# Transposing the normalised residual of groups 1 to 5 through VectorE and DRAM instead of on TensorE

## The edit

For groups 1 to 5, VectorE transposes x1 in 32x32 blocks after the low part of hidden step 2, in the same slot in which TensorE transposed it before. SyncE stores the blocks to DRAM and loads them back with the block rows exchanged. In the next slot ScalarE copies the result to `x1T_hi` in two halves ahead of the exponentials, and VectorE subtracts in two halves ahead of the first normalisation. TensorE's transposes of these groups, and its wait for `x1T_lo` ahead of the scores, are gone; the wait ahead of the first up product stays. Groups 0, 6 and 7 are as before.

```diff
+        def x1_by_dma(g):
+            return 1 <= g <= groups - 3
...
+            def move_x1(g):
+                sp.wait_ge(x1_blocks_ready, g)
+                if g > 1:
+                    sp.wait_ge(x1T_loaded, 16 * QUARTERS * (g - 1))
+                    sp.wait_ge(x1T_lo, through(g - 1))
+                sp.dma_start(x1_dram, x1_blocks[:].rearrange("p q b c r -> p q (b c r)")).then_inc(
+                    x1_blocks_stored, 16)
+                sp.wait_ge(x1_blocks_stored, 16 * g)
+                for q in range(QUARTERS):
+                    sp.dma_start(x1T_raw[q * TILE:(q + 1) * TILE].rearrange("p i b c r -> p i (b c r)"),
+                                 x1_dram[:, q].rearrange("(i r) w -> r i w", r=TILE)).then_inc(x1T_loaded, 16)
...
                 if live(g_scores) and not blocks_by_pe(g_scores):
                     move_blocks(g_scores)
+                if x1_by_dma(t - LAG_ATTN):
+                    move_x1(t - LAG_ATTN)
...
-                if live(g + LAG_FF - LAG_ATTN):
+                if live(g + LAG_FF - LAG_ATTN) and not x1_by_dma(g + LAG_FF - LAG_ATTN):
                     transpose_x1(g + LAG_FF - LAG_ATTN)
...
             def transposed_x1_hi(g):
+                if x1_by_dma(g):
+                    act.wait_ge(x1T_loaded, 16 * QUARTERS * g)
+                    act.wait_ge(up_done[steps - 1], through(g - 1))
+                    for b in range(PAIR):
+                        e = act.activation(x1T[HI][:, :, b * P:(b + 1) * P].rearrange("p c (i r) -> p c i r", r=TILE),
+                                           x1T_raw[:, :, b].rearrange("p i c r -> p c i r"), ACT.Copy)
+                    e.then_inc(x1T_hi, 1)
+                    return
...
+                if x1_by_dma(g_ff):
+                    transposed_x1_hi(g_ff)
                 for half in range(2):
                     if live(g_scores) and t > 1:
                         exponentials(g_scores, 0, half)
...
+            def transpose_x1(g):
+                if g > 1:
+                    dve.wait_ge(x1_blocks_stored, 16 * (g - 1))
+                for b in range(PAIR):
+                    dve.wait_ge(x1_ready[b], through(g))
+                    e = dve.transpose(x1_blocks[:, :, b].rearrange("p q c r -> p c q r"), x1[:, g % 2, b, :])
+                e.then_inc(x1_blocks_ready, 1)
...
             def transposed_x1_lo(g):
                 dve.wait_ge(x1T_hi, through(g))
+                if x1_by_dma(g):
+                    for b in range(PAIR):
+                        e = dve.tensor_tensor(
+                            x1T[LO][:, :, b * P:(b + 1) * P].rearrange("p c (i r) -> p c i r", r=TILE),
+                            x1T_raw[:, :, b].rearrange("p i c r -> p c i r"),
+                            x1T[HI][:, :, b * P:(b + 1) * P].rearrange("p c (i r) -> p c i r", r=TILE).bitcast(F32),
+                            ALU.subtract)
+                    e.then_inc(x1T_lo, 1)
+                    return
...
                 if live(g_out) and g_out < last:
                     layer_norm(g_out, 0)
+                if x1_by_dma(g_ff):
+                    transposed_x1_lo(g_ff)
                 if live(g_scores) and t > 1:
                     for half in range(2):
                         normalise(g_scores, 0, half)
...
+                        if m == 2 and x1_by_dma(g_attn):
+                            transpose_x1(g_attn)
-                if live(g_attn) and t > 2:
+                if live(g_attn) and t > 2 and not x1_by_dma(g_attn):
                     transposed_x1_lo(g_attn)
```

More of the change, by code:

```diff
@@ L130, in build_layer @@
         x1 = sb("x1", [P, 2, PAIR, d])
+        x1_blocks = sb("x1_blocks", [P, QUARTERS, PAIR, kd, TILE])
+        x1T_raw = sb("x1T_raw", [P, QUARTERS, PAIR, kd, TILE])
         x1T = [sb(n, [P, kd, toks], F32R) for n in ("x1T_hi", "x1T_lo")]
@@ L204, in build_layer @@
         x1T_done, x1T_hi, x1T_lo = sem("x1T_done"), sem("x1T_hi"), sem("x1T_lo")
+        x1_blocks_ready, x1_blocks_stored, x1T_loaded = (
+            sem("x1_blocks_ready"), sem("x1_blocks_stored"), sem("x1T_loaded"))
         up_done = sems("up_done", steps)
@@ L257, in wide_scores, with x1_by_pe_through @@
             return ps_scores[:].rearrange("p (h q j r) -> p h q j r", q=2, j=QUARTERS, r=TILE)[:, :, part]
+        def x1_by_dma(g):
+            return 1 <= g <= groups - 3
+        def x1_by_pe_through(g):
+            return 1 + sum(not x1_by_dma(before) for before in range(g))
         def slot_contexts(g):
@@ L322, in build_layer @@
         probs_dram = nc.dram_tensor("probs_blocks", (PAIR, P, QUARTERS, HEADS * TILE), F32, kind="Internal").ap()
+        x1_dram = nc.dram_tensor("x1_blocks_dram", (P, QUARTERS, PAIR * kd * TILE), F32, kind="Internal").ap()
         block = ctx.enter_context(nc.Block())
@@ L535, in slot_program @@
                     pool.wait_ge(h_lo[lo_first(t)], through(g_ff))
-                    pool.wait_ge(x1T_done, through(g_ff))
+                    if x1_by_dma(g_ff):
+                        pool.wait_ge(x1_blocks_ready, g_ff)
+                    else:
+                        pool.wait_ge(x1T_done, x1_by_pe_through(g_ff))
                     pool.tensor_tensor(x1[:, g_ff % 2], x1[:, g_ff % 2], row(B2),
@@ L636, in scores @@
                     pe.wait_ge(scores_biased[b], through(g - 1))
-                if b == 0 and live(g + LAG_SCORES - LAG_FF):
+                if b == 0 and live(g + LAG_SCORES - LAG_FF) and not x1_by_dma(g + LAG_SCORES - LAG_FF):
                     pe.wait_ge(x1T_lo, through(g + LAG_SCORES - LAG_FF))
@@ L668, in wide_scores_of @@
                         pe.wait_ge(scores_biased[other], through(g - 1))
-                    if live(g + LAG_SCORES - LAG_FF):
+                    if live(g + LAG_SCORES - LAG_FF) and not x1_by_dma(g + LAG_SCORES - LAG_FF):
                         pe.wait_ge(x1T_lo, through(g + LAG_SCORES - LAG_FF))
@@ L902, in transposed_x1_hi @@
             def transposed_x1_hi(g):
-                act.wait_ge(x1T_done, through(g))
+                if x1_by_dma(g):
[6 more added lines that the diff above has]
+                    return
+                act.wait_ge(x1T_done, x1_by_pe_through(g))
                 act.activation(x1T[HI][:].rearrange("p c n -> p (c n)"), ps_att[0][:, 0:kd * toks],
```

## The program it belongs to

```
scores = einsum('bhqd,bhkd->bhqk', q, k) * scaling + attn_bias     # 8 heads of 48, d = 384
ctx = softmax(scores) @ v
x1 = rmsnorm(x + ctx @ wo + bo, alpha1, gamma1)
ff = silu(x1 @ w1 + b1) @ w2 + b2                                  # 384 -> 1536 -> 384
x2 = rmsnorm(x1 + ff, alpha2, gamma2)
out = layernorm(x + x2)
```

## The kernel as it stood

| what | value |
|---|---|
| time, median of 2 runs | 374.34 us (373.96 to 374.72) |
| profiled execution, time | 375.84 us |
| profiled execution, span of the slowest core | 374.1 us |
| TensorE (PE) busy | 360.9 us, 96% of the span |
| VectorE (DVE) busy | 261.2 us, 70% |
| ScalarE (ACT) busy | 210.9 us, 56% |
| GpSimd (POOL) busy | 119.7 us, 32% |
| mean granted TensorE clock of that core | 0.993 |
| TensorE's share of the chain that ended last | 89% |

### One profiled run, no edit

The page is one execution under the profiler, slowest core; times in us unless marked ns, Lnnn a source line. Parts: engine busy times, 40 slices in busy tenths (PEclk is TensorE's granted clock), DMA queues, the critical chain, the costliest instruction groups (busy, mean ns, idle before and its releaser), DMA issues.

```text
span 374.1 us, 7795 instructions; the slowest of 8 cores (371.5 to 374.1 us)
## 1 busy us (share of the span) xinstructions
PE 360.9 (96%) x3087; PEld 349.3 (93%) x3087; DVE 261.2 (70%) x445; ACT 210.9 (56%) x576; POOL 119.7 (32%) x139
## 2 busy tenths in 40 slices
PE   8899889999999999999999999999999999999992
PEld 5799788999999999999999999999999999999991
DVE  2669887595299916996289933999459983765725
ACT  4637885983448544673629634585347821833620
POOL 1001745642713134201622216135121352432502
PEclk9999999999999999999999999999999999999997
DMA  6858448328103390136501563041631460110201
GB/s 171 246 154 275 114 99 275 101 42 250 22 2 106 81 256 12 48 83 200 122 2 58 127 206 64 1 114 30 208 60 44 155 157 2 43 44 0 86 0 42
DMA packets 27092, 38.33 MB, mean 102 GB/s; under 512 B 2864, under 2 KB 23472, under 8 KB 27056
## 3 DMA queue, kind: packets, MB, share of 16 engines
q1 hardware_dynamic: 27056, 37.83, 36.8%
HBM read 25.24 MB, written 9.44 MB: 93 GB/s over the span
## 4 chain that ended last, share of the span: by engine, by line
PE 89%; ACT 3%; DVE 3%; DMA 2%; SPq 1%; issue 0%; POOL 0%; POOLq 0%; ACTq 0%
PE ps_work L562 29%; PE ps_rows L799 27%; PE ps_scores L562 9%; PE ps_rows L562 7%; PE ps_rows L745 6%; PE ps_scores L661 3%; PE ps_work L624 2%; DMA wk_s_raw<-in_wk 2%; PE ps_scores L685 2%; PE ps_work L628 2%; PE ps_scores L606 1%; ACT probs L920 1%; PE ps_scores L745 1%; SPq L414 1%; DVE neg_max L1139 1%; DVE probs L1136 1%
## 5 line engine op out<-in xcount | busy, mean ns | idle before, releaser
L1214 DVE TENSOR_TENSOR h_lo<-h_raw,h_hi 128x512 fp32r<-128x512 f32 x48 | 37.1, 783 | 46.6 <-ACT h_hi L978 46.5
L799 PE MATMUL ps_rows<-w_s_hi,h_lo 128*128 128x384 f32 x192 | 65.3, 340 | 0.3 <-issue 0.3
L799 PE MATMUL ps_rows<-w_s_hi,h_hi 128*128 128x384 f32 x192 | 64.6, 337 | 0.0
L799 PE MATMUL ps_rows<-w_s_lo,h_hi 128*128 128x384 f32 x192 | 64.6, 336 | 0.0
L562 PE MATMUL ps_work<-x1T_lo,w_s_hi 128*128 128x256 f32 x228 | 64.4, 283 | 0.0
L562 PE MATMUL ps_work<-x1T_hi,w_s_lo 128*128 128x256 f32 x228 | 64.4, 282 | 0.0
L562 PE MATMUL ps_work<-x1T_hi,w_s_hi 128*128 128x256 f32 x228 | 64.1, 281 | 0.0
L920 ACT ACTIVATE probs<-probs,neg_max 128x128 f32<-128x128 f32 x128 | 49.6, 391 | 21.3 <-DVE neg_max L1139 21.3
L973 ACT ACTIVATE h_raw<-ps_work,cols_s 128x256 f32<-128x256 f32 x76 | 31.9, 470 | 51.5 <-PE ps_work L562 49.0
L562 PEld LDWEIGHTS ps_work<-x1T_hi,w_s_lo 128*128 128x128 f32 x228 | 42.9, 188 | 0.2 <-ACT h_raw L973 0.2
L562 PEld LDWEIGHTS ps_work<-x1T_hi,w_s_hi 128*128 128x128 f32 x228 | 43.1, 189 | 0.0
(11 more groups left out here) (197 smaller groups left out, 949.2 us busy)
## 6 DMA issues: line engine op xcount, KB each, us to landing
probs_blocks<-probs SPq DMA_DIRECT2D x12, 512.0 KB, 3.6
probs<-probs_blocks SPq DMA_DIRECT2D x48, 128.0 KB, 4.0
w_s_raw<-in_w SPq DMA_DIRECT2D x6, 768.0 KB, 11.0
x_in<-in_x SPq DMA_DIRECT2D x8, 384.0 KB, 3.5
x_last<-in_x SPq DMA_DIRECT2D x8, 384.0 KB, 3.1
xT_raw<-in_xT SPq DMA_DIRECT2D x7, 384.0 KB, 3.7
qk_last<-qk_flat SPq DMA_DIRECT2D x42, 64.0 KB, 2.4
out<-y SPq DMA_DIRECT2D x7, 384.0 KB, 3.0
```

What stands on the lines that cost most here:

```text
L799: mm = pe.matmul(ps_rows[b][:, 0:d], h[sta][:, m % H_RING, at:at + P], w2_s[mov][:, 2 * m + j], start=(m == 0 and j == 0 and i == 0), stop ...
L1214: dve.tensor_tensor(h[LO][:, m % H_RING], h_raw[:, m % H_RING], h[HI][:, m % H_RING].bitcast(F32), ALU.subtract).then_inc(h_lo[m], 1)
```

## Measured

The edit cost 1.3% of the run time.

The changed kernel takes 379.63 us (median of 11 runs, 377.34 to 382.26) against 374.72 us before (10 runs): a ratio of 1.0131, 95% interval 1.0097 to 1.0164. The prediction was 375.0 us with 377.6 us as its upper bound. Ratios leave out slow runs, in which some cores show a clock of about 0.92 (390.51 us against 375.28 us for one kernel); two of the ten runs before are such.

A forecast was written before the change was run, and what follows sets the result against it. The prediction took TensorE, busy 96% of the span, to bound the kernel. From 374.3 us it took 3.3 us for the removed transposes and added a 4.0 us wait in slot 8: 375.0 us, range 372.4 to 377.6 us.

The forecast's parts named there:

- the gain in the steady slots: TensorE's chain: the six transposes of x1 take 0.66 us a group; five groups lose them, so 3.3 us leave the path.
- VectorE's cost there: Slots 4 to 7: two block transposes at 1.0 to 1.3 us and two subtractions of about 0.56 us each still fit.
- the wait for `x1T_lo` in slot 8: First up product of group 5: VectorE's subtraction brings `x1T_lo` to about 287.6 us, so TensorE waits 4.0 us.
- TensorE then waits 287.6 - 283.64 = 4.0 us, once: Slot 8, up product of group 5: a single 4.0 us wait, with no idle time later to win it back.
- The sum: Whole kernel: 374.3 - 3.3 + 4.0 = 375.0 us; what the transposes give, slot 8 takes.
- the new trip through DRAM: Storing and reloading the transposed blocks of x1: it has about 10 us and should be hidden.
- the 3.56 us of idle time read in slot 6: VectorE after hidden step 2: it idles 3.56 us at a time, where the two new block transposes were to run.
- The way to a slower end that was named: Subtractions on runs of 32 elements take twice the estimate: slots 4 to 7 overrun, slot 8 waits 1.1 us more, 378 us.

## Review

### Why the prediction was wrong

**The main cause.** The change makes TensorE wait in slot 8, the first slot without a projection, and behind the waits its clock falls to the 1.2 GHz level. The waits are 3.5 to 4.2 us a core; the half clock adds 1.7 to 3.0 us on seven cores and 6.5 us on the slowest one, where the matmuls of slot 8 took 17.0 us (5.11 + 5.79 + 6.07) instead of 10.5 (2.83 + 3.32 + 4.32). The removed transposes give back 0.66 us a slot. With both waits taken away and all else of the change kept, the kernel took 372.96 us, 0.6% less than before; as made, it took 379.63 us, 1.3% more.

**Right: the gain in the steady slots.** Five times 0.66 us were to leave the path. Slots 4 to 6 each went from 43.33 to 42.67 us; slot 7, the last of the five, gave less (below).

**Right: VectorE's cost there.** Two transposes at 1.0 to 1.3 us and two subtractions at about 1.1 us were estimated; each pair kept VectorE busy for 1.0 us, the first hidden low part of slot 6 came 0.9 us later, and no wait for it arose.

**Right: the wait for `x1T_lo` in slot 8.** It was put at 4.0 us, because the subtraction stands behind the scores, residuals and layer norm on VectorE. With the other wait of slot 8 taken away it measured 3.8 us on every core. In the changed kernel it shows as 2.0 to 3.4 us, since a wait ahead of it had already held TensorE back.

**The step that failed: "TensorE then waits 287.6 - 283.64 = 4.0 us, once".** The sum took this wait at its own length and as the only one. With both waits of slot 8 taken away the kernel took 372.96 us; with the late `x1T_lo` alone put back it took 378.87 us, so a wait of 3.8 us cost 5.9 us. A wait of 3.7 to 3.8 us put into the unchanged kernel at the same place cost 5.5 us, and the windows of 4 us behind it show mean clocks of 0.50 to 0.94. With 4.0 us replaced by 5.9 us the sum is 374.3 - 3.3 + 5.9 = 376.9 us, still within the range. The rest comes from a gain of 2.3 us where 3.3 was counted and from the second wait, which added 0.8 us by the medians (379.63 against 378.87 us) and 1.2 us by the ratios (1.0131 against 1.0099). In the Trainium skill, "TensorE: Matmul & The Clock Gate", Part 1, What's actually happening, two states are given, 1.2 GHz after idleness and 2.4 GHz when busy. In these two levels the traces agree: in windows of 1 us core 6 of the changed kernel stands at 0.50 from 275 to 285 us and at 1.00 from 292 us on, and values in between straddle a change.

**Missed: the wait for the blocks of the probabilities.** The prediction followed the new trip through DRAM, which is indeed hidden, but not the old one ahead of it. In slot 7 VectorE finishes a layer norm later into the slot, SyncE's store of y waits for it, and the move of the blocks stands behind that store; the contexts of slot 8 waited 0.2 to 1.8 us. With that move ahead of the store the wait was gone on every core. On the slowest core the clock fell behind this wait already and stood at 0.50 until after 284 us. With this wait alone left, the kernel took 377.34 us, 4.4 us over the kernel without either wait (372.96 us), though seven of its eight cores kept full clock in the profile. The prices of the two waits don't add up: the first one holds TensorE back, and the second is shorter by it.

**Missed: the slowest of eight cores sets the time.** In the changed kernel's profile (381.4 us) the median core of each die spans 375.0 and 375.4 us, and the slowest 379.6 us, at a mean clock of 0.979 against 0.987 to 0.991 on the others. Before (375.84 us), the cores lay between 371.5 and 374.1 us. The time lies 1.7 to 1.8 us above the slowest span, so even the median cores would have given some 377 us. Where only the wait for the blocks was left, in nine of ten executions the slowest core was one whose mean clock had fallen to 0.981 to 0.987, so a fall on one core in eight was nearly always paid.

**A smaller miss: slot 6 was taken for slot 7.** In slot 7 two VectorE operations of 0.56 and 0.47 us take 2.1 and 2.0 us in both kernels. There the 3.56 us of idle time read in slot 6 was not to be had ahead of the hidden low part that follows them, and TensorE waited 0.2 us for it. So slot 7 gave 0.24 us instead of 0.66 us even with both long waits away; about half of that difference isn't named by a wait. Slot 8 stayed 0.45 us longer, in part because its up products still started right behind `x1T_lo`. The gain left is 2.3 us, not 3.3.

**The way to a slower end that was named did not occur.** It had the subtractions take twice the estimate of 1.12 us a pair; a pair took 1.0 us.

### What to carry to other kernels

Before work is taken from the bounding engine, look at the slots that lack one of the steady stages: there the same order on the other engines meets an earlier need, and one wait there can cost more than all the steady slots save (here 5.9 us against 2.3). Price a wait of TensorE with the matmuls behind it at half clock, and on many cores by the worst core. In an in-order DMA queue, look at what stands ahead of a move, not only at what the move itself needs: putting one move ahead of a store that waited for late data took a whole wait away.

### What the runs showed of the hardware

What a wait costs does not follow from its length. The same wait of 3.7 to 3.8 us, added to the unchanged kernel, made slot 8 longer by 5.4 us on core 6 and by 6.8 us on core 3: the low clock lasted about 3 us on the one and about 7 us on the other, with TensorE busy all the while. In the changed kernel core 6 stood at 0.50 for 10 us behind a wait of 1.75 us.

Behind 3.8 us the clock fell on all sixteen cores of two profiles. Short waits lie close together: in the changed kernel it fell behind 1.75 us on core 6 and not behind 1.70 us on core 0; where only the wait for the blocks was left, it fell behind 1.96 us on core 3 and not on core 0, which waited 1.11 us twice. What decides in the short cases stays open.

VectorE slowed down beside GpSimd. Two operations that took 0.56 and 0.47 us in slot 6 took 2.09 and 2.00 us in slot 7, from 255.34 to 259.36 us, while GpSimd ran two additions of 768 columns. These are the rows of GpSimd on core 6 of the changed kernel (timeline):

```profile
254.85 2.16 POOL L532 TENSOR_TENSOR x_in<-x_in,rows 128x768 f32<-128x768 f32 x1
256.98 2.15 POOL L580 TENSOR_TENSOR x_last<-x_last,rows 128x768 f32<-128x768 f32 x1
```

Each VectorE operation ends within 0.5 us behind a GpSimd operation (257.43 behind 257.01, 259.36 behind 259.13). The Trainium skill, "SBUF — State Buffer", section SBUF: two separate sides, says that the two engines share a pair of ports, which a VectorE operation with two inputs in SBUF or in a two-port mode and a GpSimd operation hold for a whole instruction, whichever came first. The rows of the addition `x<-x,rows` agree; in which mode the other operation ran no row shows, and no run here took the GpSimd work away to show the cause.
